# A graph network on one core: node blocks of four phases pipelined, the second product placed behind the next block's transposes

## The chip, the cores and the metric

The kernel runs on one core of one Trainium2 chip. The metric is the device time of one execution in microseconds (us), lower is better. The engines are TensorE (PE, matmuls; PEld is its weight load), VectorE (DVE), ScalarE (ACT), GpSimd (POOL, which here only issues indirect DMAs) and SyncE (SP, which issues plain DMAs). Each runs its own instruction stream, and they meet at semaphores.

## The reference, cut to what matters

There are 12500 nodes with 64 features and 200000 edges, sorted by target. Four small graph networks run one after the other, each added to `x` and followed by a layer norm. All of them gather rows of a node table by edge source, sum them by edge target, and then transform the nodes:

```python
# L0, four times (widths 64 -> 128 -> 64 -> 128 -> 64)
out = relu(segment_sum((h @ W)[src] * norm, dst) + b)      # third one adds the output of the first
# L2
h = relu(_gcn_conv(x, W1, b1)); h = _gcn_conv(h, W2, b2); return h @ Wl + bl
# L3, three times
h = (segment_sum(x[src] * edge_atten, dst) + x) @ W1 + b1
x = relu(relu(batch_norm(h)) @ W2 + b2)
```

`L1` computes a message per edge from both ends and is a stage of its own that the change leaves alone.

## The kernel before, in words

**Phases.** The work is nine phases, `KIND = ["wide", "narrow", "wide_skip", "residual", "conv", "conv_out", "gin", "gin", "gin"]`, counted 0 to 8. Each phase has an edge stage and then a node stage, and each needs all of the one before. In the edge stage POOL gathers a row of the table in DRAM for every edge (line 458, 14112 indirect DMAs in all), VectorE makes running sums (line 1128) and SP stores them to `partial`. In the node stage the sum of each node is gathered back from `partial`, transformed, and written to `own`, from which SP stores the next table (`store_table`, line 344); the next edge stage starts when all of it has landed (line 449).

**Blocks.** A node stage goes over `NC` = 14 blocks of `C` = 7 times 128 nodes, with h the parity of the block. `CTURNS` is 7, two blocks to a turn.

**One block of a phase with two products** (phases 0, 2, 4 and 5):

1. POOL waits for the indices `nidx[:, h]` and issues seven gathers into `agg[:, h]` (line 482).
2. VectorE adds `own` (line 1165), scales by the degree (line 1168) into `z[:, h]`, and copies the indices of the block two further into `nidx[:, h]` (line 1174).
3. TensorE transposes `z` in seven pieces into `ps_main` (line 663).
4. ScalarE copies that to `zT` (lines 806 and 807).
5. TensorE makes the first product (line 669).
6. ScalarE adds the bias and applies Relu or nothing, into `hT` (line 816), and in phase 0 also into `big` (line 812). In phase 2 VectorE adds `big` to `hT` (line 1199).
7. TensorE makes the second product, 14 matmul instructions into `ps_out[:, 0]` (line 684).
8. VectorE takes it: one operation into `own` (line 1210), and in phase 5 (`conv_out`) the bias (line 1204), the residual sum (line 1207) and five steps of `center` for the layer norm (lines 1098 to 1106).

All engines go through steps 2 to 8 of a block before they begin those of the next. Only POOL works ahead, since `agg` and `nidx` have two halves.

The node stages of `narrow` and `residual` (phases 1 and 3) have no product, and that of `gin` has one product in this loop. `Tally` counts VectorE's own steps, and `settle()` makes VectorE wait until its earlier steps are written. `HT_EXTRA` and `TURNED` turn a block number into a count of a semaphore that runs through all phases.

## Time and profile before

| | |
|---|---|
| median of 3 runs | 26024.21 us (26020.37 to 26055.32) |
| the profiled execution | 26038.86 us, with a span of 26037.0 us |
| busy over the span | POOL 18867.1 us (72%), DVE 8897.4 (34%), PE 2079.0 (8%), ACT 931.2 (4%) |
| indirect DMAs of the edge stages, line 458 | 14112, 962 ns each |
| indirect DMAs of the node stages, line 482 | 882, 973 ns each |

The span is the time between the first and the last record of the profile, and the chain that ended last is the work followed back from the last instruction. "Issue" in it is time in which an engine waited for nothing that the profile shows. In a timeline, "idle before" is how long the engine had stood still and what released it.

### The profile page before, as it was taken

The numbers are of one execution on the slowest core, as the hardware profiler recorded it, in microseconds if no ns is written. First come the engines' busy times: TensorE is split into PE (matmuls) and PEld (weight loads), VectorE is DVE, ScalarE is ACT, GpSimd is POOL, SyncE is SP. The second block draws the span as 40 slices with busy tenths as digits, with TensorE's granted clock in tenths as the row PEclk, the third lists the DMA queues.
The fourth block names the chain that finished last, engine by engine and source line by source line (L and its number), as shares of the span: only waits on it lengthen the run. The fifth ranks groups of instructions, "written<-read, shape, count | busy, mean of one in ns | idle before, by whom it ended". The sixth has DMA issues, their size and how long they took to land.

```text
span 26037.0 us, 137330 instructions
## 1 busy us (share of the span) xinstructions
PE 2079.0 (8%) x10124; PEld 1665.8 (6%) x10124; DVE 8897.4 (34%) x27437; ACT 931.2 (4%) x1379; POOL 18867.1 (72%) x18343
## 2 busy tenths in 40 slices
PE   2000100000100021111111200010010001001001
PEld 2000100000100021111111200010010000001001
DVE  7444122222222245555555422222223322332333
ACT  0000000000000011111111000000000000000000
POOL 2777677777677778888888577767757776776775
PEclk9999999999999975555555555555555555555555
DMA  3111222222222234444444422212212211221221
GB/s 111 49 48 48 61 78 78 69 78 78 61 52 52 52 91 100 99 99 100 99 100 100 128 55 52 52 45 52 52 38 53 52 50 48 52 52 45 53 52 42
DMA packets 1143020, 1743.19 MB, mean 67 GB/s; under 512 B 390041, under 2 KB 609059, under 8 KB 1142800
## 3 DMA queue, kind: packets, MB, share of 16 engines
q0 software_dynamic: 763520, 710.75, 15.8%
q1 hardware_dynamic: 379456, 1032.02, 11.0%
q14 instruction: 37, 0.30, 0.0%
q8 instruction: 7, 0.11, 0.0%
HBM read 868.05 MB, written 876.33 MB: 67 GB/s over the span
## 4 chain that ended last, share of the span: by engine, by line
POOL 65%; issue 26%; DVE 3%; PE 3%; DMA 1%; POOLq 1%; ACT 1%; DVEq 0%; SPq 0%; ACTq 0%
POOL rows L458 51%; POOL by_src L507 9%; POOL rows L493 4%; POOL agg L482 1%; DVE big L1016 1%; PE ps_main L669 1%; PE ps_out L684 1%; DMA agg<-partial,nidx 0%; PE ps_main L663 0%; PE ps_out L695 0%; PE ps_main L761 0%; DVE rows L1398 0%; PE ps_main L718 0%; ACT hT L816 0%; DVE stats L1218 0%
## 5 line engine op out<-in xcount | busy, mean ns | idle before, releaser
L458 POOL DMA_INDIRECT rows<-table,idx x14112 | 13571.7, 962 | 5160.1 <-issue 5160.1
L1128 DVE SCALAR_TENSOR_TENSOR rows<-rows,mask_g 128x64 f32<-128x64 f32 x14112 | 4027.1, 285 | 9285.0 <-DMA rows<-table,idx 7294.2
L507 POOL DMA_INDIRECT by_src<-big,add_idx x1568 | 2553.3, 1628 | 489.8 <-issue 476.4
L493 POOL DMA_INDIRECT rows<-table_s,idx x1568 | 1670.8, 1066 | 478.0 <-issue 477.0
L1123 DVE TENSOR_TENSOR rows<-rows,edge_w 128x896 f32<-128x896 f32 x336 | 367.0, 1092 | 3349.5 <-DMA rows<-table,idx 3349.5
L650 PE MATMUL ps_last<-rows,chain 128*128 128x64 f32 x18 | 6.2, 446 | 16038.3 <-DVEq L1132 16038.3
L482 POOL DMA_INDIRECT agg<-partial,nidx x882 | 858.2, 973 | 538.8 <-issue 324.5
L737 PE MATMUL ps_main<-big,own 128*128 128x128 f32 x3136 | 725.4, 425 | 4443.6 <-ACT big L864 4443.6
L650 PEld LDWEIGHTS ps_last<-rows,chain 128*128 128x128 f32 x18 | 4.6, 313 | 16039.8 <-DVEq L1132 16039.8
L737 PEld LDWEIGHTS ps_main<-big,own 128*128 128x128 f32 x3136 | 678.0, 328 | 4491.0 <-issue 4491.0
L1016 DVE TENSOR_TENSOR big<-iota_h,big 128x1792 bf16<-128x1792 bf16 x448 | 779.1, 1801 | 14.6 <-PEq L624 0.5
L793 ACT COPY carry_rows<-ps_last 128x64 f32<-128x64 f32 x9 | 1.9, 212 | 18210.3 <-PE ps_last L650 18210.3
L1340 DVE SCALAR_TENSOR_TENSOR own<-own,mask_g,big 128x128 f32<-128x128 f32 x1568 | 554.3, 354 | 234.2 <-issue 19.2
L1376 DVE SCALAR_TENSOR_TENSOR add_idx<-earlier,src_idx 128x8 uint32<-128x8 f32 x196 | 32.8, 167 | 1728.9 <-POOLq L505 1728.6
L1340 DVE SCALAR_TENSOR_TENSOR big<-big,mask_g 128x128 f32<-128x128 f32 x1372 | 486.6, 355 | 201.5
L1347 DVE SCALAR_TENSOR_TENSOR big<-w_eWt,time_c,w_ebt 128x128 f32<-128x128 f32 x1568 | 431.9, 346 | 123.3 <-DVE own L1340 116.2
L618 PE MATMUL ps_out<-big 128*128 128x98 bf16 x3136 | 291.7, 280 | 2250.3 <-DVE big L1016 2250.3
L618 PEld LDWEIGHTS ps_out<-big 128*128 128x128 bf16 x3136 | 249.6, 139 | 2292.5 <-issue 2292.5
L1356 DVE CUSTOM_DVE_ANT_0 own<-own,low 128x128 f32<-128x128 f32 x1568 | 357.7, 291 | 36.5 <-DVE mask_g L1353 36.5
L860 ACT ACTIVATE big<-big 128x1024 f32<-128x1024 f32 x196 | 207.1, 1057 | 2774.2 <-DVE big L1347 2774.2
L1134 DVE COPY idx<-src_idx 128x14 uint32 x1008 | 202.4, 201 | 260.4 <-DVE rows L1128 260.4
L864 ACT ACTIVATE big<-big 128x1024 f32<-128x1024 f32 x196 | 207.0, 1056 | 1767.2 <-DVE big L1368 1767.2
(185 smaller groups left out, 4677.0 us busy)
## 6 DMA issues: line engine op xcount, KB each, us to landing
partial<-rows SPq DMA_DIRECT2D x1008, 448.0 KB, 2.5
rows<-table,idx POOLq DMA_INDIRECT x14112, 2.4
fill_t<-zeros SPq DMA_DIRECT2D x224, 448.0 KB, 3.3
big<-sorted_src_row SPq DMA_DIRECT2D x196, 512.0 KB, 4.7
big<-fill_t SPq DMA_DIRECT2D x196, 512.0 KB, 5.7
partial<-own SPq DMA_DIRECT2D x196, 512.0 KB, 2.8
by_src<-zeros SPq DMA_DIRECT2D x112, 448.0 KB, 4.4
big<-by_src SPq DMA_DIRECT2D x112, 448.0 KB, 6.4
```

Source lines behind the costliest of these rows:

```text
L458: pool.indirect_dma_start(out=rows[:, s, u * F:(u + 1) * F], out_offset=None, in_=table, in_offset=bass.IndirectOffsetOnAxis(ap=idx[:, s, ...
L482: pool.indirect_dma_start(out=agg[:, h, c * F:(c + 1) * F], out_offset=None, in_=partial, in_offset=bass.IndirectOffsetOnAxis(ap=nidx[:, h ...
L493: pool.indirect_dma_start(out=rows_s[:, h, u * H:(u + 1) * H], out_offset=None, in_=table_s, in_offset=bass.IndirectOffsetOnAxis(ap=idx1[: ...
L507: pool.indirect_dma_start(out=by_src[u], out_offset=bass.IndirectOffsetOnAxis(ap=add_idx[:, h, u:u + 1], axis=0), in_=merged[:, h, u * H:( ...
L618: ins = pe.matmul(counts, hot_lo[:, h, u], hot_hi[:, h, u], start=False, stop=False, skip_group_check=True)
L737: ins = pe.matmul(ps_main[:, 2 * h + u // 4, (u % 4) * H:(u % 4 + 1) * H], same[:, h, u], hid[:, h, u * H:(u + 1) * H], start=True, stop=True)
L1016: return tt(target, iota_h[:, 0:width].unsqueeze(1).to_broadcast([P, n, width]), key[:, at].unsqueeze(2).to_broadcast([P, n, width]), ALU. ...
L1123: step.up(tt(fresh, fresh, weight, ALU.mult))
L1128: step.up(nc.vector.scalar_tensor_tensor(rows[:, s, u * F:(u + 1) * F], before, mask_g[:, s, u:u + 1], rows[:, s, u * F:(u + 1) * F], ALU. ...
L1340: step.up(nc.vector.scalar_tensor_tensor(target[:, h, u * H:(u + 1) * H], before, mask1_g[:, h, u:u + 1], fresh[:, h, u * H:(u + 1) * H], ...
L1347: ins = nc.vector.scalar_tensor_tensor(t_emb[:, u * H:(u + 1) * H], W["eWt"][0], time_c[:, h, u:u + 1], W["ebt"][0], ALU.mult, ALU.add)
L1356: ins = nc.vector.tensor_tensor_reduce(scratch[:, u * P:(u + 1) * P], same[:, h, u], low[:], 1.0, 0.0, ALU.mult, ALU.add, earlier[:, h, u: ...
```

## The change

Blocks of phases 0, 2, 4 and 5 overlap. TensorE's stream is now: transposes of block 0, and then for each block c its first product, the transposes of block c+1, and the second product of block c. ScalarE bends block c and then copies the transposes of block c+1. VectorE runs `take_sums` (step 2) two blocks ahead of `finish` (step 8), and one block ahead in `wide_skip`. The second product goes to `ps_out[:, h]`, so that two of them can be there at once. New waits: the transposes of the block whose half of `z` is written again, VectorE's own earlier write of `z` before `tmp` is used again, and `o_free` before the last second product. In phase 0 ScalarE writes `hT` before `big`, and signals after both, as before. The other phases go through the same new functions in their old order.

```diff
-        o_done = sem("o_done")
+        o_done, o_free = sem("o_done"), sem("o_free")
...
+        AHEAD = {"wide": 2, "wide_skip": 1, "conv": 2, "conv_out": 2}
+        AHEAD_TWO = [k for k in TURNED if AHEAD.get(KIND[k]) == 2]
...
-                with pe.Fori(0, CTURNS) as i:
-                    for h in range(2):
-                        m = (i + CTURNS * TURNED.index(k)) * 2 + h + 1
-                        pe.wait_ge(z_ready, m)
-                        pe.sem_inc(pe_go, 1)
...
-                        ins.then_inc(z_turned, 1)
-                        pe.wait_ge(zT_ready, m)
-                        pe.sem_inc(pe_go, 1)
...
-                        ins.then_inc(h_done, 1)
...
+                done = NC * TURNED.index(k)
+                def turn(c, h):
+                    pe.wait_ge(z_ready, c + (done + 1))
+                    pe.sem_inc(pe_go, 1)
+                    for b in range(C):
+                        ins = pe.transpose(ps_main[0:F, b // 4, (b % 4) * P:(b % 4 + 1) * P],
+                                           z[:, h, b * F:(b + 1) * F], ident[:])
+                    ins.then_inc(z_turned, 1)
...
+                def widen(c):
...
+                    pe.wait_ge(zT_ready, c + (done + 1))
...
...
...
+                        pe.wait_ge(skip_ready, c + 1)
+                    else:
+                        pe.wait_ge(hT_ready, c + (done + HT_EXTRA[k] + 1))
+                    pe.sem_inc(pe_go, 1)
...
+                        ins = pe.matmul(ps_out[:, h, b * F:(b + 1) * F], hT[0:wide, b * P:(b + 1) * P], second,
+                                        start=True, stop=True)
+                    ins.then_inc(o_done, 1)
+                if gin:
...
+                    turn(0, 0)
+                    with pe.Fori(0, CTURNS - 1) as i:
+                        for h in range(2):
+                            c = i * 2 + h
+                            widen(c)
+                            turn(c + 1, 1 - h)
+                            project(c, h)
+                    widen(NC - 2)
+                    turn(NC - 1, 1)
+                    project(NC - 2, 0)
+                    widen(NC - 1)
+                    if AHEAD[KIND[k]] == 2:
+                        pe.wait_ge(o_free, AHEAD_TWO.index(k) + 1)
+                    project(NC - 1, 1)
...
-                        act.wait_ge(h_done, m)
...
-                        if kind in ("gin", "wide"):
-                            for b in range(2):
-                                ins = nc.scalar.activation(big[0:wide, bass.ds((i * 2 + h) * (C * P) + b * CW, CW)],
...
-                        if kind != "gin":
-                            for b in range(2):
-                                ins = nc.scalar.activation(hT[0:wide, b * CW:(b + 1) * CW],
...
-                        ins.then_inc(hT_ready, 1)
...
+                def bend_block(c):
+                    act.wait_ge(h_done, c + (done + 1))
+                    act.sem_inc(act_go, 1)
+                    if kind != "gin":
+                        for b in range(2):
+                            ins = nc.scalar.activation(hT[0:wide, b * CW:(b + 1) * CW],
+                                                       ps_main[0:wide, 2 + b, 0:CW], bend, bias=bias)
+                    if kind in ("gin", "wide"):
+                        for b in range(2):
+                            ins = nc.scalar.activation(big[0:wide, bass.ds(c * (C * P) + b * CW, CW)],
+                                                       ps_main[0:wide, 2 + b, 0:CW], bend, bias=bias)
+                    ins.then_inc(hT_ready, 1)
...
+                    take_turned(0)
+                    with act.Fori(0, NC - 1) as c:
+                        bend_block(c)
+                        take_turned(c + 1)
+                    bend_block(NC - 1)
...
+                done = NC * TURNED.index(k) if k in MATS else 0
...
+                def take_sums(c, h, turn, free=False, first=False):
...
+                    v.wait_ge(agg_in[h], (turn + CTURNS * k) * (16 * C) + 16 * C)
+                    v.sem_inc(v_go, 1)
+                    if not free:
+                        v.wait_ge(z_turned, c + (done - 1))
+                        v.sem_inc(v_go, 1)
...
+                        if kind in AHEAD:
+                            settle()
+                            if not first:
+                                v.wait_ge(z_ready, c + done)
+                            v.sem_inc(v_go, 1)
+                        step.up(tt(tmp[:], agg[:, h], own[:, chunk], ALU.add))
+                        settle()
+                        v.sem_inc(v_go, 1)
+                        ins = tt(split(z[:, h]), split(tmp[:]), per_node(dinv, c * C), ALU.mult)
+                        if k in MATS:
+                            ins.then_inc(z_ready, 1)
...
+                    nc.vector.tensor_copy(nidx[:, h], node_idx[:, bass.ds(c * C + 2 * C, C)]).then_inc(nidx_ready, 1)
...
+                def finish(c, h, last_taken=None):
...
+                    if kind == "wide_skip":
+                        v.wait_ge(hT_ready, c + (done + HT_EXTRA[k] + 1))
+                        v.sem_inc(v_go, 1)
+                        tt(hT[:], hT[:], big[:, bass.ds(c * (C * P), C * P)], ALU.add).then_inc(skip_ready, 1)
+                    v.wait_ge(o_done, c + (done + 1))
+                    v.sem_inc(v_go, 1)
+                    product = ps_out[:, h, 0:C * F]
+                    if kind == "conv_out":
+                        v.wait_ge(z_ready, last_taken + (done + 1))
+                        settle()
+                        v.sem_inc(v_go, 1)
+                        step.up(tt(split(tmp[:]), split(product), W["cbl"][0][:].unsqueeze(1).to_broadcast([P, C, F]), ALU.add))
+                        settle()
+                        v.sem_inc(v_go, 1)
+                        step.up(tt(x_cur[:, chunk], tmp[:], x_cur[:, chunk], ALU.add))
+                        center(c)
+                    else:
+                        tt(split(own[:, chunk]), split(product), per_node(dinv, c * C), ALU.mult).then_inc(own_ready, 1)
...
+                if kind in AHEAD:
+                    ahead = AHEAD[kind]
+                    for c in range(ahead):
+                        take_sums(c, c, 0, free=True, first=c == 0)
+                    with v.Fori(0, CTURNS - 1) as i:
+                        step.enter(i, 2 * per)
+                        for h in range(2):
+                            take_sums(i * 2 + (h + ahead), (h + ahead) % 2, i + (h + ahead) // 2, free=ahead == 1)
+                            finish(i * 2 + h, h, i * 2 + (h + ahead))
+                        step.leave(CTURNS - 1)
+                    if ahead == 1:
+                        take_sums(NC - 1, 1, CTURNS - 1, free=True)
+                    else:
+                        settle()
+                        if kind != "conv_out":
+                            v.wait_ge(own_ready, NC * (k + 1) + NC - 2)
+                        v.sem_inc(o_free, 1)
+                    finish(NC - 2, 0, NC - 1)
+                    finish(NC - 1, 1, NC - 1)
+                else:
...
-                        v.wait_ge(o_done, m)
-                        v.sem_inc(v_go, 1)
-                        product = ps_out[:, 0, 0:C * F]
...
-                            tt(split(own[:, chunk]), split(product), per_node(dinv, c * C), ALU.mult).then_inc(own_ready, 1)
-                    step.leave(CTURNS)
```

## Rows read from the trace of the kernel before

**Rows 1.** The page: granted TensorE clock in 40 slices, and the chain that ended last.
```profile
PEclk9999999999999975555555555555555555555555
...
POOL 65%; issue 26%; DVE 3%; PE 3%; DMA 1%; POOLq 1%; ACT 1%; DVEq 0%; SPq 0%; ACTq 0%
```

**Rows 2.** Line 1174 in seven node stages, one row each: count, ns, first to last start.
```profile
L1174 DVE COPY nidx<-node_idx x14: 162/164/296, 2612.2 to 2798.7; 128x7 uint32 x14
...
L1174 DVE COPY nidx<-node_idx x14: 160/164/165, 4813.8 to 4934.5; 128x7 uint32 x14
...
L1174 DVE COPY nidx<-node_idx x14: 161/164/357, 6935.8 to 7125.1; 128x7 uint32 x14
...
L1174 DVE COPY nidx<-node_idx x14: 161/163/166, 9138.9 to 9265.3; 128x7 uint32 x14
...
L1174 DVE COPY nidx<-node_idx x14: 161/164/314, 16991.7 to 17162.2; 128x7 uint32 x14
...
L1174 DVE COPY nidx<-node_idx x14: 161/164/165, 19175.3 to 19407.8; 128x7 uint32 x14
...
L1174 DVE COPY nidx<-node_idx x14: 160/164/166, 21441.8 to 21555.7; 128x7 uint32 x14
```

**Rows 3.** Timeline, phase 0, third block: start us, us, engine, line, operation, idle before.
```profile
2639.49 0.63 DVE L1165 TENSOR_TENSOR tmp<-agg,own 128x448 f32<-128x448 f32 x1
...
2641.13 1.67 PE L663 MATMUL ps_main<-ident,z 128*64 128x128 f32 x7 [2.40 <-DVE z L1168]
2641.87 0.94 POOL L482 DMA_INDIRECT agg<-partial,nidx  x1 [5.81 <-DVE nidx L1174]
...
2644.02 3.32 PE L669 MATMUL ps_main<-zT,w_W 64*128 64x448 f32 x4 [1.22 <-ACT zT L807]
...
2647.55 1.16 ACT L812 ACTIVATE big<-ps_main,w_b 128x448 f32 x2 [3.67 <-PE ps_main L669]
...
2649.90 3.22 PE L684 MATMUL ps_out<-w_W,hT 128*128 128x64 f32 x14 [2.56 <-ACT hT L816]
2653.27 0.62 DVE L1210 TENSOR_TENSOR own<-ps_out,dinv 128x448 f32 x1 [12.21 <-PE ps_out L684]
```

**Rows 4.** Timeline, phase 0, its first two blocks: gathers, VectorE's take, second product.
```profile
2608.07 0.94 POOL L482 DMA_INDIRECT agg<-partial,nidx  x1 [0.30 <-issue]
2609.32 0.94 POOL L482 DMA_INDIRECT agg<-partial,nidx  x1 [0.30 <-issue]
...
2610.76 0.63 DVE L1165 TENSOR_TENSOR tmp<-agg,own 128x448 f32<-128x448 f32 x1 [15.37 <-DMA agg<-partial,nidx]
...
2611.81 1.26 POOL L482 DMA_INDIRECT agg<-partial,nidx  x1 [0.30 <-issue]
...
2618.37 0.94 POOL L482 DMA_INDIRECT agg<-partial,nidx  x1 [0.30 <-issue]
...
2621.19 3.22 PE L684 MATMUL ps_out<-w_W,hT 128*128 128x64 f32 x14 [2.56 <-ACT hT L816]
```

**Rows 5.** Timeline, phase 2, second block: first product, ScalarE, skip addition, second product.
```profile
6953.45 3.32 PE L669 MATMUL ps_main<-zT,w_W 64*128 64x448 f32 x4 [1.22 <-ACT zT L807]
...
6958.30 1.09 DVE L1199 TENSOR_TENSOR hT<-hT,big 128x896 f32<-128x896 f32 x1 [7.61 <-ACT hT L816]
6958.98 1.23 POOL L482 DMA_INDIRECT agg<-partial,nidx  x1 [0.30 <-issue]
...
6959.54 3.22 PE L684 MATMUL ps_out<-w_W,hT 128*128 128x64 f32 x14 [2.76 <-DVE hT L1199]
```

**Rows 6.** Timeline, phase 4, second block: first and second product.
```profile
17007.87 3.22 PE L669 MATMUL ps_main<-zT,w_cW 64*64 64x448 f32 x4 [1.22 <-ACT zT L807]
...
17012.51 3.22 PE L684 MATMUL ps_out<-ident,hT 64*128 64x64 f32 x14 [1.42 <-ACT hT L816]
```

**Rows 7.** Timeline, phase 5: VectorE from the second product to the next block.
```profile
19204.32 0.62 DVE L1204 TENSOR_TENSOR tmp<-ps_out,w_cbl 128x448 f32<-128x448 f32 x1 [10.96 <-PE ps_out L684]
...
19209.71 0.62 DVE L1165 TENSOR_TENSOR tmp<-agg,own 128x448 f32<-128x448 f32 x1 [0.36 <-DVE small L1106]
```

More of the change, by code:

```diff
@@ new lines, in transform_nodes @@
+                done = NC * TURNED.index(k)
[10 more added lines that the diff above has]
+                    for b in range(2):
+                        ins = pe.matmul(ps_main[0:wide, 2 + b, 0:CW], first, zT[:, b * CW:(b + 1) * CW],
+                                        start=True, stop=True)
+                    ins.then_inc(h_done, 1)
@@ new lines, in project @@
+                def project(c, h):
+                    if KIND[k] == "wide_skip":
+                        pe.wait_ge(skip_ready, c + 1)
+                    else:
+                        pe.wait_ge(hT_ready, c + (done + HT_EXTRA[k] + 1))
+                    pe.sem_inc(pe_go, 1)
+                    for b in range(C):
+                        ins = pe.matmul(ps_out[:, h, b * F:(b + 1) * F], hT[0:wide, b * P:(b + 1) * P], second,
+                                        start=True, stop=True)
+                    ins.then_inc(o_done, 1)
@@ new lines, in bend_nodes, with take_turned @@
+                done = NC * TURNED.index(k)
+                def take_turned(c):
+                    act.wait_ge(z_turned, c + (done + 1))
+                    act.sem_inc(act_go, 1)
+                    nc.scalar.copy(zT[:, 0:512], ps_main[0:F, 0])
+                    nc.scalar.copy(zT[:, 512:C * P], ps_main[0:F, 1, 0:C * P - 512]).then_inc(zT_ready, 1)
+                def bend_block(c):
+                    act.wait_ge(h_done, c + (done + 1))
+                    act.sem_inc(act_go, 1)
+                    if kind != "gin":
[3 more added lines that the diff above has]
+                    if kind in ("gin", "wide"):
+                        for b in range(2):
+                            ins = nc.scalar.activation(big[0:wide, bass.ds(c * (C * P) + b * CW, CW)],
+                                                       ps_main[0:wide, 2 + b, 0:CW], bend, bias=bias)
+                    ins.then_inc(hT_ready, 1)
@@ L819, in bend_nodes @@
+                if kind == "gin":
+                    with act.Fori(0, NC) as c:
+                        take_turned(c)
+                        bend_block(c)
+                else:
+                    take_turned(0)
+                    with act.Fori(0, NC - 1) as c:
+                        bend_block(c)
+                        take_turned(c + 1)
+                    bend_block(NC - 1)
                 if kind == "gin":
@@ new lines, in finish_nodes @@
+                if kind in AHEAD:
[4 more added lines that the diff above has]
+                        step.enter(i, 2 * per)
+                        for h in range(2):
+                            take_sums(i * 2 + (h + ahead), (h + ahead) % 2, i + (h + ahead) // 2, free=ahead == 1)
[3 more added lines that the diff above has]
+                        take_sums(NC - 1, 1, CTURNS - 1, free=True)
+                    else:
+                        settle()
+                        if kind != "conv_out":
[3 more added lines that the diff above has]
+                    finish(NC - 1, 1, NC - 1)
+                else:
+                    with v.Fori(0, CTURNS) as i:
+                        step.enter(i, 2 * per)
+                        for h in range(2):
+                            c = i * 2 + h
+                            if kind == "narrow":
+                                v.wait_ge(own_ready, c + NC * (k + 1))
+                            elif kind == "residual":
+                                settle()
+                            take_sums(c, h, i, free=kind != "gin")
+                            if kind != "gin":
+                                finish(c, h)
+                        step.leave(CTURNS)
```

105 lines of the change are left out of this document (25 added, 80 removed).

## The prediction

> **What bounds the kernel now.** I read the page first, for what carries the end. The reader is to see that POOL holds 65% of the chain that ended last, and "issue", mostly the 0.3 us between two indirect DMAs, 26% [rows 1]. That is edge work, which the change leaves alone. TensorE, VectorE and ScalarE have 7% of the chain together. So the question is what a node stage costs, and what sets its pace.
>
> For that I took one line that runs once in each block, the index copy of line 1174, stage by stage [rows 2]. From first to last start are 13 periods. They are 14.35 us in phase 0 (2612.2 to 2798.7), 14.56 in phase 2, 13.12 in phase 4 and 17.88 in phase 5. The stages without a second product in the loop are quicker: 9.28 in phase 1 (narrow), 9.72 in phase 3 (residual) and 8.76 in phase 6 (gin).
>
> The timeline of one block of phase 0 says why [rows 3]. POOL's first gather of the block after next starts at 2641.87, after 5.81 us of waiting for the index copy. VectorE takes its sums at 2639.49 and the product at 2653.27, idle for 12.21 us before it. Between these, TensorE and ScalarE work one after the other. A block costs the sum of its steps, and POOL, able to work ahead, stands still in each. The stages lie on the path to the end: the next edge stage needs the whole table.
>
> The most that could be gained is therefore small. Were all four stages at gin's 8.76, it would be 13 x (59.91 - 35.04) = 323 us.
>
> **The new pace.** In a pipelined stage the slowest of three loops sets the period.
>
> *POOL.* In phase 0 its second block of gathers starts at 2609.32 and its third at 2618.37, with no wait between: 9.05 us [rows 4]. Seven undisturbed gathers take 8.76, the pace of gin [rows 2]. The rest is one gather of 1.26 us instead of 0.94, beside VectorE's take [rows 4]. Two halves of `nidx` are enough to hold this pace: the last gather of a block starts 1.25 us before the next block's first (2608.07, 2609.32), its data releases VectorE 2.69 us later (2610.76), and the index copy follows within 2 us, while POOL is busy with the other half until 2618.37. In phase 2 the skip addition beside a gather lengthens that gather to 1.23 us [rows 5], which makes about 9.35.
>
> *TensorE with ScalarE.* In phase 0 the first product starts at 2644.02 and the second at 2649.90, 5.88 us later [rows 3]. The transposes of the next block (1.67 us) now stand between. They can start 3.32 + 0.15 us after the first product does and are done at 5.15, so ScalarE's four operations cover them. Then come 3.22 us of the second product and a hand-over of about 0.15: the loop is 9.25 us. The copies to `zT` run beside the second product. In phase 2 the two products are 6.09 apart (6953.45 to 6959.54), with the skip addition in between [rows 5], so the loop is 9.46. In phase 4 they are 4.64 apart [rows 6]. Here the transposes do not fit under ScalarE: 3.22 + 1.67 + 0.3, then 3.22 + 0.15, makes 8.56 of TensorE alone. The second product's row is 3.22 us in phase 4 as in phase 0, although the granted clock there is half (1.2 GHz) and in phase 0 nine tenths or more (2.4 GHz) [rows 1, 3, 6], so I give these loops no other price at another clock. If the cover in phase 0 is lost because `z` comes late, the 1.67 us of transposes come on top.
>
> *VectorE.* Its heaviest block is that of phase 5: 5.39 us from taking the product (19204.32) to the next take (19209.71) [rows 7], and about 1.8 for the take itself (1.64 of them lie between 2639.49 and 2641.13 [rows 3]), so 7.2. That is below POOL's pace. But POOL is slowed by company. The nearest row is phase 3, whose block has the same centering and one vector operation more, at 9.72 [rows 2]. I take 9.65 for phase 5.
>
> So the periods become: phase 0 9.25 (TensorE and ScalarE, POOL close behind), phase 2 9.46 (the same loop), phase 4 9.05 (POOL), phase 5 9.65 (POOL).
>
> **The sum.** Over 13 periods phase 0 gains 13 x 5.10 = 66.3, phase 2 13 x 5.10 = 66.3, phase 4 13 x 4.07 = 52.9 and phase 5 13 x 8.23 = 107.0, together 292.5 us. Against that stands a cost paid once in each stage. Block 0's second product used to start at 2621.19 [rows 4]. It now stands behind the transposes of block 1, whose last gather starts at 2618.37 - 1.25 = 2617.12. With 2.69 to VectorE and 1.64 to TensorE they start at 2621.45 and end at 2623.2. That is 2.0 us a stage, 8 us in all. At the end of a stage the last block still runs its own chain as before. In phase 5 VectorE's `finish` of block 12 must be done first; it can start when that of block 11 ends, some 8 us before the last product is there, so its 5.4 us fit.
>
> The new waits cost nothing that shows. The transposes that allow `z` to be written again are more than a gather period old. `o_free` comes after the `finish` of block 11, while TensorE still has the second product of block 12 and the first of block 13 to do. What queues behind it is the last second product, and VectorE behind that. The separate pieces of stream before and after the loops have no row. I bound them by nothing and by 2 us a stage, and take nothing. SP's table stores move with `finish` and are released one by one as before.
>
> The saving is 292.5 - 8 = 284.5 us. The profiled execution took 26038.9, so the same execution would take 25754. The median of the runs was 14.7 us below that one, which gives 25740 us, 1.1% less.
>
> **Bounds.** Periods could be as low as 9.2, 9.3, 8.76 and 9.3, and as high as 9.7, 9.9, 9.4 and 10.3 (both loops slowed by each other's waits, with one more stretched gather of 0.3 us in each block, in phase 5 two). The saving is then 13 x (59.91 - 36.56) - 8 = 296, or 13 x (59.91 - 39.3) - 16 = 252: 25728 to 25772. The runs themselves scatter from -4 to +31 us around their median.
>
> **A rule that speaks against it.** The row shows a gather stretched from 0.94 to 1.26 us beside the take [rows 4], and a whole block of eleven vector operations at 9.72 [rows 2]. The Trainium skill, "SBUF — State Buffer", section "Summary: rules for kernel authors", says that a VectorE operation with two SBUF inputs and a GpSimd operation that reads SBUF shut each other out until the first one ends. The rows show a part of that at most: by this rule phase 3's block would be well over 12 us. What it would make here is the second rival.
>
> **The rivals.**
>
> 1. *VectorE and POOL exclude each other.* Each vector operation with two inputs in SBUF, and each copy, then adds its own duration to POOL's 8.76: 1.4 us in phases 0 and 4, 2.5 in phase 2 with the addition of 1.09, about 3.45 in phase 5. The periods are 10.16, 11.25, 10.16 and 12.2, the saving 13 x (59.91 - 43.77) - 8 = 202, the time 25822. For it: the stretched gathers. Against it: 9.28 and 9.72 in phases 1 and 3.
> 2. *The index copy stays the bound.* If VectorE, standing in `finish`, takes its sums so late that POOL waits for the copy in every block, the period is gathers 8.76 + landing 2.69 - 1.25 + take and copy 1.6, about 11.8 us, and more in phase 5, say 13.5. The saving is 13 x (59.91 - 48.9) - 8 = 135, the time 25889. Against it: VectorE has at least 2 us of room in each block.
> 3. *Slower: the next block's gathers come onto the path of this block's product.* Should POOL not run ahead, each block is gathers 8.76, landing 1.4, take 1.64, transposes 1.67, second product 3.4, taking it 0.6, and in phase 5 the rest of `finish`, 17.5 to 22 us, on average 18.6. It turns to a loss from the present mean of 59.91 / 4 = 14.98 on. The time would be 26024 + 52 x 3.6 + 8 = 26219. Against it: POOL works ahead already [rows 4].
> 4. *Nothing moves.* It would need the stage to be hidden behind the edge work, and nothing of the next phase starts before the table is stored.
>
> **How the numbers follow.** My forecast has a chance of 0.80, rival 1 0.09, rival 2 0.05, rival 3 0.03 and rival 4 0.03. The likeliest time is 25740. The range takes the bounds of 25728 to 25772 with the scatter of the runs, and reaches part of the way to rival 1: 25710 to 25795. Faster by over 0.2% (52 us, about what a measurement can tell from no change) are the forecast and rivals 1 and 2, 0.94 together. Within 0.2% is rival 4 with 0.03, slower is rival 3 with 0.03.
>
> **What the changed profile should show.** The index copy should have periods of 9.25, 9.46, 9.05 and 9.65 in phases 0, 2, 4 and 5 and be unchanged elsewhere. POOL's waits for it in these stages should be gone after the first blocks. In phase 0 the transposes should stand between the two products with ScalarE still the releaser of the second. The first table gather of each next phase should come earlier by about 64, 64, 51 and 105 us. The prediction is wrong if POOL's gathers grow by more than 0.3 us for each vector operation beside them, if a loop over TensorE has a wait that I did not place, or if the edge stages take another time than before.

## The result and the profile after

The changed kernel took 25752.1 us (25748.17 to 25758.63, 4 runs). The kernel before, with a fourth run beside these, had a median of 26039.76 us. The ratio is 0.9885, with a 95% interval from 0.9873 to 0.9898: 1.15% faster. The forecast was 25740 us in a range from 25710 to 25795. On a second chip the same two kernels took 25996.71 and 25694.44 us (ratio 0.9883, 0.9867 to 0.9900), 302 us apart, on a third 26006.05 and 25694.95 (0.9881, 0.9865 to 0.9898).

The page of the changed kernel, its span and the chain that ended last:

```profile
span 25746.3 us, 137603 instructions
...
POOL 67%; issue 26%; DVE 3%; PE 2%; DMA 1%; POOLq 1%; DVEq 0%; ACT 0%; SPq 0%; ACTq 0%
```

Against [rows 1], where the span was 26037.0 us, POOL has 2 points more of the chain and TensorE and ScalarE one less each. The chain is made of the same parts. Only the stages between the edge stages are shorter.

The index copy, which is now line 1222, in the node stages of phases 0, 1, 2, 4 and 5 (count, ns, first to last start). These answer to [rows 2]:

```profile
L1222 DVE COPY nidx<-node_idx x14: 163/172/363, 2610.4 to 2725.5; 128x7 uint32 x12, 128x7 uint32<-128x7 uint32 x2
...
L1222 DVE COPY nidx<-node_idx x14: 160/164/165, 4746.1 to 4867.3; 128x7 uint32 x14
...
L1222 DVE COPY nidx<-node_idx x14: 161/164/359, 6870.1 to 6992.7; 128x7 uint32 x12, 128x7 uint32<-128x7 uint32 x2
...
L1222 DVE COPY nidx<-node_idx x14: 162/164/353, 16858.4 to 16973.2; 128x7 uint32 x12, 128x7 uint32<-128x7 uint32 x2
...
L1222 DVE COPY nidx<-node_idx x14: 163/195/360, 18989.8 to 19106.7; 128x7 uint32 x12, 128x7 uint32<-128x7 uint32 x2
```

A thirteenth of the distance is the period. In phase 0 it is 8.85 us (14.35 before), in phase 2 9.43 (14.56), in phase 4 8.83 (13.12) and in phase 5 8.99 (17.88). Phase 1, whose order is the old one, has 9.32 (9.28). In phase 0 the copy belongs to VectorE's take, which can run at most two blocks ahead of TensorE, so TensorE's own pace is the better reading, from the second product, now line 689, in phases 0, 2, 4 and 5:

```profile
L689 PE MATMUL ps_out<-w_W,hT x196: 311/421/447, 2621.0 to 2741.0; 128*128 128x64 f32 x196
...
L689 PE MATMUL ps_out<-w_W,hT x196: 314/421/447, 6881.2 to 7006.2; 128*128 128x64 f32 x196
...
L689 PE MATMUL ps_out<-ident,hT x196: 417/418/473, 16869.2 to 16985.6; 64*128 64x64 f32 x196
...
L689 PE MATMUL ps_out<-w_cWl,hT x196: 417/417/473, 19000.5 to 19119.1; 64*128 64x64 f32 x196
```

A product is 14 instructions, and its last one starts 2.80 us after its first (2.66 to 2.83 in all blocks of this trace). So phase 0 runs at (2741.0 - 2621.0 - 2.80) / 13 = 9.01 us, phase 2 at 9.40, phase 4 at 8.74 and phase 5 at 8.91.

One block of phase 0 in the timeline answers to [rows 3] (start us, us, engine, line, operation, idle before and its releaser):

```profile
2660.51 3.35 PE L677 MATMUL ps_main<-zT,w_W 64*128 64x448 f32 x4
...
2662.42 0.62 DVE L1214 TENSOR_TENSOR tmp<-agg,own 128x448 f32<-128x448 f32 x1 [6.83 <-DMA agg<-partial,nidx]
2663.06 0.95 POOL L486 DMA_INDIRECT agg<-partial,nidx  x1 [0.30 <-issue]
...
2663.99 1.16 ACT L846 ACTIVATE hT<-ps_main,w_b 128x448 f32<-128x448 f32 x2 [5.95 <-PE ps_main L677]
...
2664.05 1.67 PE L668 MATMUL ps_main<-ident,z 128*64 128x128 f32 x7 [0.19 <-DVE z L1217]
...
2665.04 1.16 ACT L850 ACTIVATE big<-ps_main,w_b 128x448 f32 x2
...
2666.35 3.22 PE L689 MATMUL ps_out<-w_W,hT 128*128 128x64 f32 x14 [0.62 <-ACT big L850]
...
2669.50 3.35 PE L677 MATMUL ps_main<-zT,w_W 64*128 64x448 f32 x4
```

There are four things to see. The first product starts at 2660.51 and the second at 2666.35, 5.84 us later, with ScalarE as the releaser, as before. The transposes of the next block lie between, from 2664.05 to 2665.72, under ScalarE's four operations (2663.99 to 2666.20). The next first product starts at 2669.50, 3.15 us after the start of the second product, with no idle time. And the gather beside the take, at 2663.06, takes 0.95 us, not 1.26 as in [rows 4].

From the first gather of a node stage to the first table gather of the next phase, worked out from the starts of the two gather lines in both profiles (us):

| phase | before | after | saved | predicted |
|---|---|---|---|---|
| 0 | 215.4 | 146.8 | 68.6 | 64.3 |
| 2 | 217.6 | 152.2 | 65.4 | 64.3 |
| 4 | 197.3 | 143.4 | 53.9 | 50.9 |
| 5 | 283.5 | 169.6 | 113.9 | 105.0 |
| sum | | | 301.8 | 284.5 |

The spans of these two profiles differ by 290.7 us, 11 less than the stages save. The eight edge stages of phases 1 to 8 took 15893 us in the profile after and 15875 in the one before, 18 more. The next section asks whose these 18 us are.

### The profile page after: what moved, and what is told of

It is laid out like the page before. It is cut to its first block, busy times and chain, and to the rows that moved or that the text cites. A ratio compares the mean times of both kernels' runs of the same rounds, so it can differ in the third digit from the quotient of the medians.

```text
span 25746.3 us, 137603 instructions
## 1 busy us (share of the span) xinstructions
PE 2067.1 (8%) x10124; PEld 1661.7 (6%) x10124; DVE 8895.5 (35%) x27437; ACT 930.6 (4%) x1379; POOL 18891.5 (73%) x18343
## 4 chain that ended last, share of the span: by engine, by line
POOL 67%; issue 26%; DVE 3%; PE 2%; DMA 1%; POOLq 1%; DVEq 0%; ACT 0%; SPq 0%; ACTq 0%
POOL rows L462 52%; POOL by_src L511 9%; POOL rows L497 4%; POOL agg L486 2%; DVE big L1061 1%; DMA agg<-partial,nidx 1%; PE ps_out L725 0%; PE ps_out L689 0%; PE ps_main L677 0%; PE ps_main L791 0%; DVE rows L1482 0%; PE ps_main L748 0%; DVE stats L1302 0%; PE ps_main L749 0%; DVE rows L1173 0%
```

## The experiments

### One swap on TensorE

```diff
                             widen(c)
-                            turn(c + 1, 1 - h)
+                            pe.wait_ge(z_ready, c + (done + 2))
                             project(c, h)
+                            turn(c + 1, 1 - h)
...
```

The last two blocks, which stand behind the loop, are swapped in the same way.

> The changed kernel with one swap: TensorE makes a block's second product before the transposes of the next block, everything else as changed (a wait for the next block's sums stays where it was, so that the halves of the product buffer are safe). Theory (the slowest of three loops sets the period, and the transposes must hide under ScalarE's work): each block then pays transposes and the copy to zT in the open, 2.89 us. The loops become 5.84 + 3.3 + 2.9 = 12.0 us in phase 0 (from 9.0), 12.3 in phase 2 (from 9.4), 10.85 in phases 4 and 5 (from 8.8 and 9.0). That is 13 x (3.0 + 2.9 + 2.0 + 1.85) = 127 us, so about 25880. Rival (what matters is only that VectorE takes sums ahead and POOL never waits; TensorE's order is immaterial): within 10 us of 25752.

Measured: 25803.67 us, 0.9926 of the kernel before (0.9909 to 0.9942), 109 us more than the changed kernel on the same chip (25694.44). The second product in phases 0 and 5:

```profile
L689 PE MATMUL ps_out<-w_W,hT x196: 420/421/444, 2614.8 to 2769.6; 128*128 128x64 f32 x196
...
L689 PE MATMUL ps_out<-w_cWl,hT x196: 417/418/444, 19054.6 to 19196.0; 64*128 64x64 f32 x196
```

That is (154.8 - 2.80) / 13 = 11.69 us a block in phase 0 and 10.66 in phase 5. Phases 2 and 4 had 12.00 and 10.66. Expected were 12.0, 10.85, 12.3 and 10.85. A node stage cost 33.5, 34.1, 23.6 and 21.3 us more than in the unaltered kernel beside it. So the order that the change is named after carries 112 of its 302 us. The other 190 come with what both versions share, VectorE's early take and the two halves of the product buffer; the two were not tried apart. The rival, for which this order was immaterial, is out.

### One block ahead in place of two

```diff
-        AHEAD = {"wide": 2, "wide_skip": 1, "conv": 2, "conv_out": 2}
+        AHEAD = {"wide": 1, "wide_skip": 1, "conv": 1, "conv_out": 1}
```

> The changed kernel with VectorE taking sums one block ahead in all four phases, not two. Theory of the loops: phases 0 and 4 have so little to finish (one operation of 0.62 us) that the take after it still comes before the transposes are due, so their periods stay within 0.3 us of 9.0 and 8.8. In phase 5 the 5.4 us of finish now stand between the product and the next take: 5.4 + 1.64 + 1.67 + 3.4 = 12.1 us for a block instead of 9.0, 13 x 3.1 = 40 us. So about 25795, all of the loss in phase 5. Rival (the second block ahead is what lets POOL run without waiting): all three phases lose, 2 us and more a block, over 25840.

Measured: 25739.2 us, 45 more than the changed kernel beside it. The node stages of phases 0, 2, 4 and 5 took 146.6, 151.2, 144.4 and 210.8 us, against 146.6, 151.4, 143.0 and 169.4. Phase 5's second product, and who waited for it:

```profile
L689 PE MATMUL ps_out<-w_cWl,hT x196: 417/417/473, 18965.5 to 19125.2; 64*128 64x64 f32 x196
...
  DVE tmp L1256: 71.5, 14
```

The period is 12.07 us (12.1 expected), and VectorE now waits 5.1 us for each product. The second block ahead is worth 41 us in phase 5, where taking a product costs 5.4 us, and next to nothing in phases 0 and 4, where it is one operation. POOL needs it only there: in phases 0 and 4 it never waited for the index copy with one block ahead either, and in phase 5, where the copy now comes late with the take, it stood for 2.3 to 4.2 us in each block from the sixth on. So the rival, a loss in all the phases, is out.

### Phase 5 alone

```diff
-        AHEAD = {"wide": 2, "wide_skip": 1, "conv": 2, "conv_out": 2}
+        AHEAD = {"conv_out": 2}
```

The other phases with two products ran in the old order, on TensorE and ScalarE too.

> Only phase 5 is pipelined, phases 0, 2 and 4 run their blocks in the old order. Theory (the stages are serial and their savings add, phase 5 alone saves 114 us between its first gather and the next phase's first): 114 us under the kernel before, about 25910 to 25925, with the node stages of phases 0, 2 and 4 as long as before (215, 218 and 197 us). Rival (part of the measured gain is not in the node stages but in how the changed program happens to run its edge stages): phase 5 saves its 114 but the total does not follow, or other stages move by more than 10 us.

Measured: 25874.95 us, 0.9953 of the kernel before (0.9937 to 0.9970), 121.8 us less than it. The first gather of phase 5's node stage and the first of the next edge stage:

```profile
L486 POOL DMA_INDIRECT agg<-partial,nidx x98: 940/944/1286, 19113.4 to 19237.1; - x98
...
L462 POOL DMA_INDIRECT rows<-table,idx x14: 940/944/945, 19283.3 to 19299.6; - x14
```

19283.3 - 19113.4 is 169.9 us, as in the full change (169.4), and phases 0, 2 and 4 took 214.3, 217.4 and 197.1 us, as before. The stage saves 113 us of the 121.8. The stretch with L1 in it, which no edit touches, was 5831 us here and 5858 and 5870 in the two profiles of the kernel before. By its letter the rival had asked for such a move of over 10 us, but the next section shows this stretch to move by as much without any link to an edit. So the node stages' savings stand by themselves and add.

### Two kernels once more

> The changed kernel once more, unaltered. What I want is the scatter of its edge stages: in the first profile of it the nine edge stages took together 18 us more than in the profile of the kernel before. If that is a price of the change, this profile shows it again, stage by stage (phase 4 and 8 by 4 to 5 us). If it is scatter, the stages lie elsewhere in it. Time 25752 within 10 us either way.

> The kernel before once more, unaltered, for the scatter of its edge stages: whether the nine stages take in sum what they did in its first profile, and how far a single stage moves between two executions.

Measured: 25694.44 us for the changed kernel (on the second chip) and 26008.13 us for the kernel before (one run, on yet another chip). The eight edge stages took 15854 us in this profile of the changed kernel and 15863 in this one of the kernel before. In their first profiles it was 15893 and 15875. The difference changed its sign, so the 18 us do not come with the change. The traces show where they were. This is the edge gather in the first profile of the changed kernel and in its copy (shortest, median and longest in ns):

```profile
L462 POOL DMA_INDIRECT rows<-table,idx x14112: 940/947/2317, 456.2 to 25482.9; - x199
...
L462 POOL DMA_INDIRECT rows<-table,idx x14112: 938/944/2300, 458.2 to 25429.5; - x199
```

Undisturbed gathers followed each other in 1.2502 us in that first profile and in 1.2483 in each of the thirteen others, the kernel before included. Over the 12544 gathers of the eight stages that is some 24 us. Why that execution had it is not known.

The node stages hardly scatter: phase 0 was 215.4 and 215.5 us before, 146.8 and 146.6 after. The stretch from phase 3's first node gather to phase 4's edge stage, with all of L1 in it, lay between 5831 and 5872 us in the fourteen profiles, without a link to what I had altered.

### Five gathers in place of seven

```diff
-                        for c in range(C):
+                        for c in range(NG[k]):      # 5 in phases 0, 2, 4 and 5
                             pool.indirect_dma_start(
                                 out=agg[:, h, c * F:(c + 1) * F], out_offset=None, in_=partial,
```

> The changed kernel with five gathers a block in place of seven in phases 0, 2, 4 and 5: two of a block's seven groups of nodes are left at zero sums, so part of the result is not computed. Theory (three loops, the slowest counts): without POOL's 8.76 us floor each phase shows its TensorE loop. Phase 0 stays at 9.0 us a block (it is bound there already), phase 2 falls from 9.43 only to about 9.3, phases 4 and 5 from 8.83 and 8.99 to about 8.6. Altogether some 10 us less. Rival (POOL's gathers and their landing set the pace in all four, and the others only look busy): the periods fall towards 5 x 1.25 + 0.2 = 6.5 us, some 100 us in all.

The kernel leaves out two of a block's seven gathers in these phases, so its result is not the right one; only its pace is of use. Measured: 25647.27 us in one run, some 47 less than the unaltered kernel took on the second chip. The second product, line 691 here, in phases 0, 2, 4 and 5:

```profile
L691 PE MATMUL ps_out<-w_W,hT x196: 421/421/447, 2611.6 to 2731.1; 128*128 128x64 f32 x196
...
L691 PE MATMUL ps_out<-w_W,hT x196: 421/421/447, 6860.6 to 6983.6; 128*128 128x64 f32 x196
...
L691 PE MATMUL ps_out<-ident,hT x196: 417/417/473, 16826.1 to 16932.5; 64*128 64x64 f32 x196
...
L691 PE MATMUL ps_out<-w_cWl,hT x196: 417/417/473, 18938.4 to 19044.8; 64*128 64x64 f32 x196
```

The periods are 8.98, 9.25, 7.97 and 7.97 us. So in phase 0 TensorE and ScalarE are the bound, with seven gathers too. In phases 4 and 5 it was POOL: without it TensorE does a block in 7.97. My figure for that loop, 8.56, was too high, since the three groups of matmuls follow each other without a hand-over. The rival's 6.5 us is out. The four stages became 41 us shorter, where I had expected 10: 24 are periods, and 17 are their starts, which I had left out (block 0's second product came 4.1 us sooner after the first gather in phase 0, and 4.2, 4.9 and 3.6 us in the others).

Phase 2 is the close case, 9.40 with seven gathers and 9.25 with five. With seven it is POOL's too. The transposes of phase 2 in the changed kernel, and what they waited for:

```profile
L668 PE MATMUL ps_main<-ident,z x98: 392/421/421, 6870.4 to 6994.2; 128*64 128x128 f32 x98
...
  DVE z L1217: 39.9, 14
```

TensorE stood still for `z` before the transposes of all 14 blocks: for 18.9 us at the stage's start, and for 1.2 to 3.2 us each time after it. POOL, whose gathers `z` waits for, had no more than 0.31 us before any gather, and its gathers were held for 0.59 us a block, most of it beside the skip addition. With five gathers TensorE waits for `z` in two blocks only, and for the skip addition instead. In phase 0 the wait for `z` ends after half of the stage (2.67 us in the second block, 0.19 in the seventh, none from the eighth on).

### What holds a gather up

My sum had 9.65 us for phase 5, and 8.9 to 9.0 was measured. So I looked at where the gathers of all stages were stretched. Phase 1 of the changed kernel (its copy on the second chip), one take:

```profile
4770.99 0.63 DVE L1214 TENSOR_TENSOR tmp<-agg,own 128x448 f32<-128x448 f32 x1 [6.27 <-DMA agg<-partial,nidx]
4771.85 0.62 DVE L1217 TENSOR_TENSOR z<-tmp,dinv 128x448 f32<-128x448 f32 x1 [0.24 <-DVE tmp L1214]
4772.08 1.22 POOL L486 DMA_INDIRECT agg<-partial,nidx  x1 [0.30 <-issue]
...
4772.62 0.62 DVE L1231 TENSOR_TENSOR tmp<-z,w_b 128x448 f32<-128x448 f32 x1
4773.39 0.62 DVE L1235 SCALAR_TENSOR_TENSOR own<-tmp,dinv 128x448 f32 x1
4773.60 1.23 POOL L486 DMA_INDIRECT agg<-partial,nidx  x1 [0.30 <-issue]
```

The gather of 4772.08 starts inside the operation that ends at 4772.47, and takes 1.22 us. The one of 4773.60 starts inside the operation that ends at 4774.01, and takes 1.23. Gathers that only have such an operation start while they run take 0.94. If the start decides, a pause on VectorE should help.

```diff
+                        if kind == "narrow":
+                            step.up(nc.vector.memset(pause[:], 0.0))     # 128 or 512 columns
                         step.up(tt(tmp[:], agg[:, h], own[:, chunk], ALU.add))
```

The kernel with 128 columns also had ScalarE's signal for `hT` in phase 0 moved ahead of its writing of `big`.

> The changed kernel with two edits in different stages. (1) In phase 0 ScalarE signals hT after its two operations, before it writes big. Theory: the TensorE loop of phase 0 loses up to 1.1 us and POOL becomes the bound, the period falls from 9.0 to 8.85. (2) In phase 1 (narrow), whose code the change left as it was, VectorE does an idle memset of 128 columns (about 0.25 us with its gap) before each take. Theory: a gather is held up only if it starts while a VectorE operation with two SBUF inputs runs, until that one ends; at present two gathers of a block do, 0.3 us each, and the pause moves their starts into gaps between operations. So more work on VectorE makes the block shorter: from 9.3 to about 8.9 us. Rival (each such operation costs POOL its share whenever it comes): 9.3 or longer.

> The changed kernel, with a memset of 512 columns (about 0.65 us with its gap) before each take of phase 1 only. Theory of the start: the gathers' starts fall into operations again, one or two of a block are held up by 0.12 to 0.4 us, and the period is about 9.2, that is back up from the 8.9 of the short pause. Rival (a pause of any length helps by giving POOL room, or none does): the same as with the short one, or 9.3 plus what the pause adds.

Measured: 25708.34 and 25705.87 us, one run each. The same place with 512 columns:

```profile
4772.08 0.48 DVE L1216 MEMSET pause<- 128x512 f32 x1 [5.42 <-DMA agg<-partial,nidx]
4772.48 0.56 DVE L1217 TENSOR_TENSOR tmp<-agg,own 128x448 f32<-128x448 f32 x1
4773.26 0.95 POOL L487 DMA_INDIRECT agg<-partial,nidx  x1 [0.30 <-issue]
4773.28 0.63 DVE L1220 TENSOR_TENSOR z<-tmp,dinv 128x448 f32<-128x448 f32 x1 [0.24 <-DVE tmp L1217]
...
4774.06 0.62 DVE L1234 TENSOR_TENSOR tmp<-z,w_b 128x448 f32<-128x448 f32 x1
4774.51 0.99 POOL L487 DMA_INDIRECT agg<-partial,nidx  x1 [0.30 <-DVE nidx L1225]
```

The memset of 0.48 us delays the start of the take by only 0.40 (and the operation behind it by 0.34), and the one of 128 columns by 0.08. The first gather now starts at 4773.26, in the gap between two operations (4773.04 to 4773.28), and takes 0.95. The second starts 0.17 us before the end of one and takes 0.99. The period of phase 1 is 8.87 us with 512 columns, from 9.28, and 9.28 with 128 columns. Both forecasts of the period were wrong, since I had taken the pause for its whole length and a gap. By the true delays, which I knew only afterwards, the rule of the start gives what was measured: 0.08 leaves both starts inside operations, 0.40 frees one and nearly frees the other. One more operation a block made the stage 5.3 us shorter (132.2 us, where every profile without this pause had 136.7 to 138.1), so the rival, a fixed cost for each operation, is out.

The early signal took phase 0 from 9.01 to 8.72 us a block and its stage from 146.6 to 142.8 us (2 us less were expected, 3.8 came).

Two runs with a pause can't carry a rule, but the fourteen traces hold thousands of such starts. In the node stages 1329 gathers started inside an operation with two SBUF inputs, more than 0.045 us behind its start and with more than 0.125 us of it left. Every one of them took 0.944 us and the rest of the operation less 0.125 (0.118 to 0.132), 1.84 us at most. The 369 that started inside an operation with one SBUF input, and the 242 inside one that reads PSUM, each with more than 0.2 us left, took 0.95 at most. Four rows of phase 3 show the difference (the changed kernel's copy):

```profile
8991.32 0.62 DVE L1143 TENSOR_REDUCE small<-x_cur  x1 [0.22 <-DVE x_cur L1242]
8991.45 0.94 POOL L486 DMA_INDIRECT agg<-partial,nidx  x1 [0.30 <-issue]
...
8992.53 0.63 DVE L1147 TENSOR_TENSOR own<-x_cur,small  x1
8992.69 1.28 POOL L486 DMA_INDIRECT agg<-partial,nidx  x1 [0.30 <-issue]
```

The first gather starts 0.13 us into a reduction of one input and takes 0.94. The second starts 0.16 us into an operation with two, of which 0.47 is left, and takes 1.28.

### The same in the edge stages

In an edge stage the running sums stand beside five gathers of each group of 14 (the changed kernel's copy, first row 14 operations together):

```profile
3514.52 5.90 DVE L1173 SCALAR_TENSOR_TENSOR rows<-rows,mask_g 128x64 f32<-128x64 f32 x14 [11.10 <-DMA rows<-table,idx]
3515.63 0.95 POOL L462 DMA_INDIRECT rows<-table,idx  x1 [0.30 <-issue]
...
3519.38 0.99 POOL L462 DMA_INDIRECT rows<-table,idx  x1 [0.30 <-issue]
...
3532.13 3.74 DVE L1173 SCALAR_TENSOR_TENSOR rows<-rows,mask_g 128x64 f32<-128x64 f32 x9 [11.18 <-DMA rows<-table,idx]
```

The gather of 3519.38 takes 0.99 us, and the next group's sums come 17.61 us after these, not 17.465.

```diff
                         v.wait_ge(rows_in[s], (i + TURNS * k) * (16 * U) + 16 * U)
                         v.sem_inc(v_go, 1)
+                        if not weighted:
+                            nc.vector.memset(pause[:, 0:384], 0.0)       # or 192
```

> The changed kernel, with an idle memset of 384 columns on VectorE before the running sums of each group of 14 gathers, in the edge stages of phases 0 to 5. In phase 1 a pause of 512 columns moved the operation behind it by 0.40 us and one of 128 columns by 0.08, so this one should move the sums by 0.29. Theory of the start (a gather is held up only if it starts inside a VectorE operation with two SBUF inputs, until that one ends): now a group takes 17.61 us, 14 x 1.2475 = 17.465 without any hold. The sums are 0.285 us every 0.423 us, almost exactly three to a gather, so all five gathers beside them start at nearly the same place, 0.20 to 0.26 us into an operation. Moved by 0.29 they start in the gap between two. Each edge stage of phases 1 to 5 falls from 1984.5 to about 1970 us, some 75 us in all, with one more instruction in each group. Rival (VectorE's work slows POOL in proportion to it): no change, or up to 10 us longer.

> The same with 192 columns, which should move the sums by 0.13 us. Theory of the start: the five gathers now start 0.07 to 0.13 us into an operation and are held up by about 0.12 to 0.18 us each, 0.6 us or more a group in place of 0.15, if the two keep that place to each other. Each edge stage of phases 1 to 5 gets longer, by 20 to 50 us, 100 to 250 us in all. A shorter pause than the other one, and a slower kernel. Rival: as with 384 columns, within 10 us.

Measured: 25700.13 and 25715.25 us, one run each. The edge stages of phases 1 to 5 took 9902 us with 384 columns and 9926 with 192, against 9919 in the unaltered copy: 17 less and 7 more, where 75 less and 100 to 250 more were expected. Phase 0's edge stage, in which VectorE is busy for 866 us and not for 475 as in phase 1's, became 12.6 us longer with 384. The signs for phases 1 to 5 are those of the theory, but the sizes failed.

What the pauses did can be added up in the traces. In every profile but the first of the changed kernel, the five stages last 9864 us (within 1 us) and the time by which their stretched gathers exceed 0.944 us. That excess was 54 to 62 us without a pause, 62 with 192 columns and 38 with 384 (and 38 again in the version of the next section). So 384 columns do take holds away, and the 7 us of 192 columns are scatter. The timeline of the 384 run shows why no more came of it. Two groups that follow each other, the sums and the gathers after their start:

```profile
3473.43 5.78 DVE L1176 SCALAR_TENSOR_TENSOR rows<-rows,mask_g 128x64 f32<-128x64 f32 x14
3474.32 0.96 POOL L463 DMA_INDIRECT rows<-table,idx  x1 [0.30 <-issue]
3475.58 1.00 POOL L463 DMA_INDIRECT rows<-table,idx  x1 [0.30 <-issue]
...
3491.12 5.84 DVE L1176 SCALAR_TENSOR_TENSOR rows<-rows,mask_g 128x64 f32<-128x64 f32 x14
3491.95 0.94 POOL L463 DMA_INDIRECT rows<-table,idx  x1 [0.30 <-issue]
```

The sums start 0.89 us before the next gather in the first group, which has four stretched gathers (0.96 to 1.00 us), and 0.83 in the second, which has none. The third operation starts 2 x 0.423 us after the first, so the one gather comes just after its start and the other just before it. Over all of phase 1, 55 of the 56 groups with 0.83 us or less had no stretched gather, and the 37 with 0.85 or more had three or four. The distance wanders from 0.72 to 0.91 us from group to group, so a fixed pause can't hold the gathers in a gap. The holds are small because little of an operation of 0.285 us is left: 0.19 at most where a gather is held, which less 0.125 is 0.06. It is the rule of the node stages.

### What the runs pointed to, together

The early signal, 512 columns in the node stages of phases 1 and 3, and 384 in the edge stages of phases 1 to 5.

> The changed kernel with what the runs pointed to: ScalarE's early signal in phase 0 (3.8 us off that stage), the pause of 512 columns in the node stages of phases 1 and 3 (5.3 us off the one where it was run, the other untried), and the pause of 384 columns in the edge stages of phases 1 to 5 (3.4 us off each). Theory: the stages are serial and the savings add, 3.8 + 5.3 + 5 + 17 = 31 us under the changed kernel on the same chip, 0.12%. Rival (the differences of a few us between stages are scatter between executions): within 10 us of it.

> The changed kernel unaltered, on the same chip as the combined version beside it, as its measure: 25700 to 25750 us by the earlier runs, 1.15% below the kernel before.

Measured: 25679.9 us (25676.76 to 25682.27) against 25694.95 (25693.13 to 25699.84) for the changed kernel on the same chip, and 26006.05 for the kernel before: 0.9876 of it (0.9859 to 0.9892). The two ranges do not touch, and the version is 15 us ahead of the changed kernel, half of what I expected. In its profile the five edge stages are 21 us shorter than in the one beside it, phase 0's stage 3.3, phase 1's 4.2, and phase 3's block takes 9.53 us in place of 9.72. The stretch with L1 was 12 us longer, within what it did in other profiles.

## Why the prediction was right

**Which stages, and that they lie on the path.** Right: phase 5 alone gave its 113 us and left the others where they were.

**The three loops.** Right in kind. TensorE with ScalarE bounds phase 0 and POOL bounds phases 4 and 5: with fewer gathers the pace of phase 0 stayed and that of the other two fell by 0.8 and 0.9 us. In phase 2 the prediction named the wrong one of two loops that lie close together. It had TensorE's at 9.46 and POOL's at "about 9.35". Measured were 9.25 for TensorE's loop with five gathers, and TensorE waiting for `z` in every block with seven. That the transposes are free only under ScalarE's work was shown by the swap, 11.7 to 12.0 us a block in phases 0 and 2 without it.

**The sizes.** The sum was 17 us short, all of it in the periods. By the second product, phase 5 came at 8.91 us and phase 4 at 8.74, where the prediction says "I take 9.65 for phase 5" and 9.05 for phase 4: 9.6 and 4.0 us more saved. I had read a stretched gather as a price of VectorE's company. It is one of the place of its start. The other term is the "hand-over of about 0.15" in TensorE's loops. In phase 0 the next first product came 3.15 us after the second, not 3.37, so the block took 8.99 and the stage's mean was 9.01, in place of 9.25: 3.1 us. Phase 2's 9.40 was forecast at 9.46, 0.8 us, and that it came so near is luck, since the loop that the prediction had at 9.46 takes 9.25 and the other one set the pace. The cost of a stage's start, taken as 2.0 us in each, was 1.4, 1.8, 2.8 and 2.9 us in phases 0, 2, 4 and 5 (in phase 0, 22.10 us from the first gather to block 0's second product, 20.66 before). These are 8.9 us for the 8 of the sum, right in total and not stage by stage.

**The median.** That the first comparison gave 25752 for the 25740 predicted was luck in part. Its edge stages lost 18 us, for a reason that is not the change's, and the node stages gained 17 us over the sum. On the other two chips the saving was 302 and 311 us between medians, where I had 284.5.

**The rule that spoke against it.** The Trainium skill, "SBUF — State Buffer", section "Summary: rules for kernel authors", has the second to issue wait until the first has finished, where VectorE has two SBUF inputs and the GpSimd operation reads SBUF. The gathers of this kernel agree for the one direction: a gather that starts inside an operation with two SBUF inputs takes its 0.944 us and the rest of that operation less 0.125. For the other direction they agree for an instant only. An addition that starts while a gather runs keeps its 0.62 us; one that had started less than 0.05 us before a gather took up to 0.70, and that gather 0.94. Rival 1, which is the one that follows from the rule (the prediction calls it the second), had priced every operation in full, and so gave 25822. One gather can be stretched by more than the 0.3 us that the prediction named as a sign against it, up to 1.73 us beside the skip addition of 1.09, but most gathers start outside such operations: their mean in the node stages went from 973 to 982 ns. Rival 2 asked for an index copy that POOL waits for. Behind the first gather of a stage no gather had more idle time before it than 0.31 us.

**Rivals 3 and 4** did not come up. Even with the swap the kernel stayed 0.7% under the one before.

## What to carry to other kernels

Where blocks run one after the other through several engines, write down each loop's time from one block's timeline and take the slowest. A group of instructions that must move ahead is free only where the engine would otherwise wait for another, and how far ahead an engine must run is set by the longest piece of work that stands between two of its deadlines (here 5.4 us of finish in one phase and 0.6 in the others). Before pricing contention as so much for each operation, look at which instances were stretched and what ran at their start.

## What the runs showed of the hardware

- A POOL indirect DMA that started inside a VectorE operation with two SBUF inputs took longer by the rest of the operation less 0.125 us: 0.28 us with 0.39 left, 0.05 with 0.17 left, 0.78 with 0.91 left of the skip addition of 1.09 us, and 0.06 at most with the sums of 0.285 us. With less than 0.125 us left it took 0.94 to 0.96.
- One that started before the operation, inside an operation that reads PSUM, or inside one with one SBUF input, took 0.94 to 0.96. Where the operation had started less than 0.05 us before the gather, the gather took its 0.94 and the operation up to 0.70 in place of 0.62.
- The small copy of VectorE (128x7 uint32) is held the other way: 0.16 us alone, and 0.36 when it starts while a gather runs, ending with that gather:

```profile
2636.80 0.95 POOL L486 DMA_INDIRECT agg<-partial,nidx  x1 [0.30 <-issue]
...
2637.38 0.36 DVE L1222 COPY nidx<-node_idx 128x7 uint32 x1
```

- A VectorE memset in front of an operation that does not wait for it costs less than its time: one of 0.17 us delayed the next start by 0.08, and one of 0.48 us by 0.40.
- An "idle 0.30, released by the index copy" before a gather is no wait. Every gather behind another has 0.30 us before it, whatever name stands there.
